# Attention with paged keys on one core: the last of 64 steps written as a function of its own, in two pairs of heads

## The chip, the cores and the metric

The kernel runs on one core of one Trainium2 chip. The metric is the device time of one execution in microseconds (us), as the median of several. In the listings PE is the matrix engine (PEld its weight loads), DVE the vector engine, ACT the scalar engine, POOL the GpSimd engine, SP the engine that issues most transfers.

## What is computed

Two residual layers run one after the other on `x` of shape (8, 128, 512). The first is a linear layer with a low-rank addition. The second is attention with 32 query heads in 8 groups of 4; each group shares one key head and one value head. The keys and values are 512 cached positions fetched through a page table and the 128 new ones.

```
q = rope(rmsnorm(x Wq^T));  k = rope(rmsnorm(x Wk^T));  v = x Wv^T
scores = q [kc, k]^T / sqrt(128), masked;  probs = softmax(scores)   # 128 x 640 per head
o = probs [vc, v]
x = x + concat(o) Wo^T                                               # 512 columns out
```

## The kernel before

The work of the second layer is cut into 64 steps: `group(g, ...)` runs for each of the 8 key heads, and inside it a loop runs over the 8 batch rows `b`. Step `s = 8g + b` treats the 4 query heads of one key head for one batch row. Each engine has its own program (`@block.tensor`, `@block.scalar`, `@block.vector`, `@block.gpsimd`, `@block.sync`), which is written out by hand in the order in which that engine will run it; nothing reorders it. Engines wait for each other on counting semaphores (`pe.wait_ge(...)`, `.then_inc(...)`).

Matrix products keep float32 accuracy by splitting each operand into a rounded part `hi` and a rest `lo`; `split3` issues the three products hi·hi, lo·hi and hi·lo. ACT makes `hi` (a copy that rounds), DVE makes `lo` (`low`, a subtraction).

A step goes as follows. The PE multiplies queries with keys (`scores`, two banks of PSUM `ps_s` per head, so head 2 needs the banks of head 0 back). DVE adds the mask and takes the maximum (`maximum`); ACT takes the exponential and its sum (`exp`); DVE inverts the sum (`inverse`); heads 0 to 2 are then multiplied with it on POOL, head 3 on ACT (`normalise`). The PE turns the 128 x 640 probabilities of the 4 heads in five tiles of 128 keys (`transpose_p`, one bank for the 4 heads of a tile), ACT and DVE split each tile (`split_p`), and the PE multiplies it with the values (`times_v`, five tiles summed into `ps_o`, 512 columns for 4 heads). ACT and DVE split the result (`split_o`). The output product with `Wo` (`project_out`, 512 columns, summed over 4 heads into one bank of `ps_r`) and its addition to the result `acc` (`accumulate`) are done in the next step. Meanwhile the PE computes the next step's queries, keys and values (`project_q`, `project_kv`), which fills the time in which DVE, ACT and POOL work on the softmax.

The last step (`s = 63`) has no next step to project for. Before the change it goes through the same loop with those parts left out. On the PE this order stands in it: scores of heads 0 and 1; the whole output product of step 62; scores of heads 2 and 3; transposes and value products. Behind the loop come the output product of the last step itself, one addition of 128 x 512 and one store (line numbers of the profile: scores, value products and output products are all issued at L286 to L288, transposes of the probabilities at L452, the maximum at L858, exp at L610, POOL's multiplication at L987, ACT's at L615, the hi copies at L623 and L627, the lo subtractions at L724, the addition at L881, the store at L355).

The store of batch row `b` waits for the addition of that row; the program ends when all stores have landed.

Of the kernel before, what the change touches and what calls it, by code (L numbers as in the profile page):

```python
# [20 lines left out]
ALU = mybir.AluOpType  # L21
# [6 lines left out]
P = 128  # L28
# [37 lines left out]
def cond_resid_kernel(nc, x, xT, WT, bias, lora_A, lora_B, wqkv, wo, kv, ident, rope_rows, keys, ints, out):  # L66
    with ExitStack() as ctx:
# [109 lines left out]
        key_pos = wo_raw[:, 0]  # L177
        squares_0 = [rot2[:, h * D:(h + 1) * D] for h in range(1 + REP)]
        squares = [b_all[:, h * D:(h + 1) * D] for h in range(REP)] + [h_all[:]]
        k_bounce = nc.dram_tensor("k_bounce", (2, P, CT, D), F32).ap()  # L180
        kv_quads = kv.rearrange("(r t) n -> r (t n)", t=CT)

# [90 lines left out]
        acc_done = sem("acc_done")  # L273


        block = ctx.enter_context(nc.Block())

        def over_groups(group):
# [13 lines left out]
        def _(sp):  # L292
# [49 lines left out]
            for s in range(HK * B - 3):  # L342
# [7 lines left out]
                    sp.wait_ge(wo_lo_dve, (g + 1) * HALF_O)  # L350
                    sp.dma_start(wo_raw[:], wo[g + 1]).then_inc(wo_in, 16)
                turn_pages(s + 3)
            for b in range(B):
                sp.wait_ge(acc_done, (HK - 1) * B + b + 1)
                sp.dma_start(out[b], acc[:, b]).then_inc(out_done, 16)  # L355
            sp.wait_ge(out_done, 16 * B)


        @block.tensor
        def _(pe):  # L360
# [76 lines left out]
            def project_out():  # L437
                for h in range(REP):
                    mm = split3(pe, ps_r[:, MISC], oT_hi[:, h * P:(h + 1) * P], oT_lo[:, h * P:(h + 1) * P],
                                wo_hi[:, h], wo_lo[:, h], h == 0, h == REP - 1)  # L440
                mm.then_inc(proj_out_done, 1)

            def transpose_p(s, t):
                if t == 0:
                    pe.wait_ge(max_step, (s + 1) * REP)
                for h in range(REP):
                    if t == 0:
                        if h < REP - 1:
                            pe.wait_ge(prob_pool, s * (REP - 1) + h + 1)
                        else:  # L450
                            pe.wait_ge(prob_act, s + 1)
                    mm = pe.transpose(ps_s[:, t % 4, h * P:(h + 1) * P], prob[:, h, t * P:(t + 1) * P], eye[:])  # L452
                mm.then_inc(pT_done, 1)
# [33 lines left out]
            def group(g, first, last):  # L487
                for b in range(B):
                    s = g * B + b
                    project_next = not (last and b == B - 1)  # L490
                    finish_before = not (first and b == 0)
                    bn = (b + 1) % B
                    pe.wait_ge(q_lo, s + 1)
                    scores(s, b, 0)
                    if first and b == 0:
# [39 lines left out]
                        times_v(s, b, t)  # L535

            over_groups(group)
            pe.wait_ge(o_lo, HK * B)
            project_out()


        @block.scalar
        def _(act):
# [83 lines left out]
                nc.scalar.activation(oT_hi[:], ps_o[:], ACT.Copy).then_inc(o_hi, 1)  # L627


            split_xT(0)  # L630
            for k in range(KT):
                act.wait_ge(lw_in[k], 16)
# [26 lines left out]
            def group(g, first, last):  # L659
                for b in range(B):  # L660
                    s = g * B + b
                    project_next = not (last and b == B - 1)
                    bn = (b + 1) % B
                    if not (first and b == 0):
                        split_o(s - 1)
                    if b == 1:
# [40 lines left out]
                        split_wqkv(g + 1, (1,))  # L707

            over_groups(group)
            split_o(HK * B - 1)  # L710


        @block.vector
        def _(dve):
# [160 lines left out]
            def split_o(s):  # L875
                dve.wait_ge(o_hi, s + 1)
                low(oT_lo[:], ps_o[:], oT_hi[:]).then_inc(o_lo, 1)

            def accumulate(s, b):
                dve.wait_ge(proj_out_done, s + 1)  # L880
                v.tensor_tensor(acc[:, b], ps_r[:, MISC], acc[:, b], ALU.add).then_inc(acc_done, 1)  # L881
# [22 lines left out]
            def group(g, first, last):  # L904
                for b in range(B):
                    s = g * B + b
                    project_next = not (last and b == B - 1)
                    finish_before = not (first and b == 0)
                    bn = (b + 1) % B
                    if bn == 0:  # L910
                        split_o(s - 1)
                    maximum(s, b, 0)
# [44 lines left out]
                        split_wqkv(g + 1, (0,))  # L957

            over_groups(group)
            split_o(HK * B - 1)  # L960
            accumulate(HK * B - 1, B - 1)


        @block.gpsimd
        def _(pool):
# [116 lines left out]
            def group(g, first, last):  # L1082
                for b in range(B):
# [3 lines left out]
                    bn = (b + 1) % B  # L1087
                    if s:
                        rms_q(s, b)
                    if project_next:  # L1090
                        if not (first and b == 0):
                            pool.wait_ge(pv_done, s * NT)
                        split_v(s + 1, bn)
# [62 lines left out]
```

## Time and profile before

| | us |
|---|---|
| median of 3 runs (lowest, highest) | 1163.08 (1163.05, 1163.7) |
| the profiled execution's own time | 1162.6 |
| its span in the trace | 1160.7 |
| PE busy | 1133.6 (98%) |
| DVE busy | 890.2 (77%) |
| POOL busy | 828.2 (71%) |
| ACT busy | 804.6 (69%) |

Times inside the trace count from the start of the span. The own time is 1.9 us longer than the span, and the median of the runs is 0.5 us above the own time. The last step begins on the PE at 1136.25 us.

### The profile page before, as it was taken

What the parts mean: (1) busy time and instruction counts of PE and PEld (TensorE: products, weight loads), DVE (VectorE), ACT (ScalarE), POOL (GpSimd) and SP (SyncE); (2) the same over time, 40 slices, a digit from 0 to 9 for tenths busy, and PEclk for the clock granted to TensorE, in tenths of its full rate; (3) what the DMA queues carried; (4) which work ended last, traced back from release to release, by engine and by line L of the source; (5) the groups of instructions that cost most, each with busy time, mean ns of one, the idle gap of its engine ahead of it and who ended that gap; (6) DMA issues with size and microseconds to landing.
All of it is one profiled execution on the core that took longest, in us unless ns stands there. A gap on an engine that the chain in (4) does not pass through costs nothing.

```text
span 1160.7 us, 19903 instructions
## 1 busy us (share of the span) xinstructions
PE 1133.6 (98%) x6636; PEld 992.8 (86%) x6636; DVE 890.2 (77%) x2100; ACT 804.6 (69%) x2081; POOL 828.2 (71%) x1094
## 2 busy tenths in 40 slices
PE   8899999999999999999999999999999999999997
PEld 6578888888888888888888888888888888888886
DVE  6687777877787778777787778877777777887774
ACT  4367767766767777776677667677677766776764
POOL 6867767866777677777678676776777766876661
PEclk9999999999999999999999999999999999999999
DMA  7544321441333432343124323234324422321310
GB/s 246 127 129 108 74 64 46 128 102 45 74 85 84 105 73 58 106 110 73 42 69 126 94 55 73 62 103 109 74 45 120 108 65 48 73 65 46 73 55 28
DMA packets 185661, 97.76 MB, mean 84 GB/s; under 512 B 138324, under 2 KB 171348, under 8 KB 183512
## 3 DMA queue, kind: packets, MB, share of 16 engines
q1 hardware_dynamic: 175688, 62.15, 22.1%
q0 software_dynamic: 9728, 34.08, 10.3%
q8 instruction: 53, 0.87, 0.3%
q14 instruction: 48, 0.39, 0.1%
q10 hardware_dynamic: 144, 0.26, 0.1%
HBM read 77.60 MB, written 18.87 MB: 83 GB/s over the span
## 4 chain that ended last, share of the span: by engine, by line
PE 82%; DVE 8%; ACT 4%; POOL 4%; DMA 1%; issue 1%; SPq 0%; DVEq 0%; POOLq 0%
PE ps_r L286 12%; PE ps_r L287 11%; PE ps_r L288 11%; PE ps_s L452 10%; PE ps_s L286 6%; PE ps_o L286 6%; PE ps_s L287 6%; PE ps_s L288 6%; PE ps_o L288 6%; PE ps_o L287 6%; PE ps_r L419 2%; DVE prob L858 1%; ACT prob L610 1%; POOL rs L993 1%; POOL wqkv_lo L1032 1%; ACT pT_hi L623 1%
## 5 line engine op out<-in xcount | busy, mean ns | idle before, releaser
L610 ACT ACTIVATE prob<-prob,neg_max,rs 128x640 f32<-128x640 f32 x256 | 236.5, 924 | 147.2 <-DVE neg_max L864 147.2
L858 DVE CUSTOM_DVE_ANT_0 prob<-ps_s,mask 128x640 f32<-128x640 f32 x256 | 209.0, 816 | 121.1 <-PE ps_s L288 118.4
L987 POOL TENSOR_SCALAR prob<-prob,inv_sum 128x640 f32<-128x640 f32 x192 | 212.6, 1113 | 65.8 <-DVE inv_sum L869 64.0
L724 DVE TENSOR_TENSOR pT_lo<-ps_s,pT_hi 128x512 fp32r<-128x512 f32 x256 | 164.4, 683 | 24.1 <-ACT pT_hi L623 23.4
L287 PE MATMUL ps_r<-wqkv_lo,x1T_hi 128*128 128x512 f32 (+1 forms) x512 | 173.2, 338 | 0.0
L286 PE MATMUL ps_r<-wqkv_hi,x1T_hi 128*128 128x512 f32 (+1 forms) x512 | 173.2, 338 | 0.0
L288 PE MATMUL ps_r<-wqkv_hi,x1T_lo 128*128 128x512 f32 (+1 forms) x512 | 173.1, 338 | 0.0
L623 ACT ACTIVATE pT_hi<-ps_s 128x512 fp32r<-128x512 f32 x256 | 139.6, 600 | 46.4 <-PE ps_s L452 46.3
L452 PE MATMUL ps_s<-eye,prob 128*128 128x128 f32 x1280 | 164.2, 275 | 5.4 <-ACT prob L615 3.3
L452 PEld LDWEIGHTS ps_s<-eye,prob 128*128 128x128 f32 x1280 | 148.3, 141 | 24.6 <-ACT prob L615 5.2
L286 PE MATMUL ps_s<-kT_hi,qT_hi 128*128 128x320 f32 x512 | 159.0, 311 | 0.3 <-DVE qT_lo L724 0.3
L287 PE MATMUL ps_s<-kT_lo,qT_hi 128*128 128x320 f32 x512 | 158.5, 309 | 0.0
L288 PE MATMUL ps_s<-kT_hi,qT_lo 128*128 128x320 f32 x512 | 158.3, 309 | 0.0
L286 PE MATMUL ps_o<-pT_hi,v_hi 128*128 128x512 f32 x256 | 112.1, 438 | 3.8 <-DVE pT_lo L724 3.8
L288 PEld LDWEIGHTS ps_r<-wqkv_hi,x1T_lo 128*128 128x128 f32 x512 | 96.5, 188 | 11.4
L991 POOL TENSOR_SCALAR ssb<-ss 128x4 f32<-128x4 f32 x64 | 12.7, 198 | 129.7 <-ACT b_all L583 129.0
L286 PEld LDWEIGHTS ps_r<-wqkv_hi,x1T_hi 128*128 128x128 f32 x512 | 96.3, 188 | 9.7 <-issue 0.8
L287 PEld LDWEIGHTS ps_r<-wqkv_lo,x1T_hi 128*128 128x128 f32 x512 | 96.3, 188 | 9.0
L286 PE MATMUL ps_r<-wo_hi,oT_hi 128*128 128x512 f32 x256 | 101.6, 397 | 1.4 <-DVE oT_lo L724 1.4
L286 PEld LDWEIGHTS ps_s<-kT_hi,qT_hi 128*128 128x128 f32 x512 | 96.6, 189 | 6.6 <-issue 0.7
L287 PEld LDWEIGHTS ps_s<-kT_lo,qT_hi 128*128 128x128 f32 x512 | 96.8, 189 | 5.7
L969 POOL DMA_INDIRECT kv_raw<-kv,idx x64 | 73.2, 1143 | 39.7 <-POOL v_lo L982 35.7
(170 smaller groups left out, 2837.3 us busy)
## 6 DMA issues: line engine op xcount, KB each, us to landing
k_bounce<-kv_raw SPq DMA_DIRECT2D x64, 256.0 KB, 2.6
k_blocks<-k_bounce SPq DMA_DIRECT2D x256, 64.0 KB, 4.3
wqkv_raw<-wqkv SPq DMA_DIRECT2D x8, 1536.0 KB, 8.7
wo_raw<-wo SPq DMA_DIRECT2D x8, 1024.0 KB, 6.5
out<-acc SPq DMA_DIRECT2D x8, 256.0 KB, 2.4
wo_raw<-WT SPq DMA_DIRECT2D x4, 256.0 KB, 4.2
acc<-x SPq DMA_DIRECT2D x1, 1024.0 KB, 5.4
kv_raw<-kv,idx POOLq DMA_INDIRECT x64, 5.0
```

Source lines behind the costliest of these rows:

```text
L286: pe.matmul(o, w_hi, m_hi, start=first, stop=False)
L287: pe.matmul(o, w_hi, m_lo, start=False, stop=False)
L288: return pe.matmul(o, w_lo, m_hi, start=False, stop=last)
L419: mm = pe.transpose(ps_r[:, PROJ_KV, h * P:(h + 1) * P], rot[:, h * D:(h + 1) * D], eye[:])
L452: mm = pe.transpose(ps_s[:, t % 4, h * P:(h + 1) * P], prob[:, h, t * P:(t + 1) * P], eye[:])
L610: nc.scalar.activation(prob[:, h], prob[:, h], ACT.Exp, scale=rs[:, b % 2, h:h + 1], bias=neg_max[:, h:h + 1], accum_out=row_sum[:, h:h + ...
L623: nc.scalar.activation(pT_tiles[t][0], ps_s[:, t % 4], ACT.Copy).then_inc(p_hi, 1)
L724: return v.tensor_tensor(dst, whole, hi.bitcast(F32), ALU.subtract)
L858: v.tensor_tensor_reduce(out=prob[:, h].rearrange("p (a n) -> p a n", a=2), in0=ps_s[:, 2 * (h % 2):2 * (h % 2) + 2, 0:NH], in1=mask[:, b] ...
L969: q.indirect_dma_start(out=kv_raw[:, s % 2].rearrange("p t n -> p (t n)"), out_offset=None, in_=kv_quads, in_offset=bass.IndirectOffsetOnA ...
L987: q.tensor_scalar(prob[:, h], prob[:, h], inv_sum[:, h:h + 1], 1.0, ALU.mult, ALU.mult).then_inc(prob_pool, 1)
L991: q.tensor_scalar(ssb[:, 0:REP], ss[:, b % 2, 0:REP], D * EPS, 1.0, ALU.add, ALU.mult).then_inc(ss_q_biased, 1)
```

## The change

The last step leaves the common loop on every engine and gets a `last_step` of its own. The 4 heads are taken as two pairs, `half` 0 (heads 0 and 1) and `half` 1 (heads 2 and 3). Each pair has its own banks for the transposes (`last_bank`: two banks of two key tiles and one of one), its own tiles for the split probabilities (`last_p`) and the split result (`last_o`), both laid into `wqkv_hi` and `wqkv_lo`, and its own bank for the value product (`last_pv`), now 256 columns wide. The output product of step 62 is cut in two: heads 0 and 1 ahead of the scores of heads 2 and 3, the other two behind them. Heads 2 and 3 are normalised on DVE instead of POOL and ACT. The last output product is computed by column halves `c` in two banks (`last_out`), and each half is added and stored by itself.

```diff
+        last_bank = [[ps_r[:, PROJ_Q], ps_r[:, PROJ_KV], ps_s[:, 0]], [ps_s[:, 1], ps_s[:, 2], ps_s[:, 3]]]
+        last_pv = [ps_o[:, 0:PAIR], ps_r[:, PROJ_Q, 0:PAIR]]
+        last_out = [ps_r[:, MISC, 0:PAIR], ps_r[:, PROJ_KV, 0:PAIR]]
+        TILES = [(0, 2), (2, 4), (4, 5)]
...
-            for b in range(B):
+            for b in range(B - 1):
                 sp.wait_ge(acc_done, (HK - 1) * B + b + 1)
                 sp.dma_start(out[b], acc[:, b]).then_inc(out_done, 16)
+            for c in range(2):
+                sp.wait_ge(last_acc, c + 1)
+                sp.dma_start(out[B - 1][:, c * PAIR:(c + 1) * PAIR], acc[:, B - 1, c * PAIR:(c + 1) * PAIR]).then_inc(out_done, 16)
...
+            def last_step(s, b):
+                pe.wait_ge(q_lo, s + 1)
+                scores(s, b, 0)
+                scores(s, b, 1)
+                pe.wait_ge(o_lo, s)
+                for h in (0, 1):
+                    split3(pe, ps_r[:, MISC], oT_hi[:, h * P:(h + 1) * P], oT_lo[:, h * P:(h + 1) * P],
+                           wo_hi[:, h], wo_lo[:, h], h == 0, False)
+                scores(s, b, 2)
+                scores(s, b, 3)
+                for h in (2, 3):
+                    mm = split3(pe, ps_r[:, MISC], oT_hi[:, h * P:(h + 1) * P], oT_lo[:, h * P:(h + 1) * P],
+                                wo_hi[:, h], wo_lo[:, h], False, h == REP - 1)
+                mm.then_inc(proj_out_done, 1)
+                for half in range(2):
+                    if half == 0:
+                        pe.wait_ge(prob_pool, s * (REP - 1) + 2)
+                        pe.wait_ge(max_step, s * REP + 3)
+                    else:
+                        pe.wait_ge(last_norm, 2)
+                        pe.wait_ge(max_step, (s + 1) * REP)
+                    for bank, (t0, t1) in zip(last_bank[half], TILES):
+                        for t in range(t0, t1):
+                            for h in range(2):
+                                n = ((t - t0) * 2 + h) * P
+                                mm = pe.transpose(bank[:, n:n + P], prob[:, 2 * half + h, t * P:(t + 1) * P], eye[:])
+                        mm.then_inc(last_pT[half], 1)
+                pe.wait_ge(vc_ready, (s + 1) * 2)
+                for half in range(2):
+                    for t in range(NT):
+                        pe.wait_ge(last_plo[half], t // 2 + 1)
+                        mm = split3(pe, last_pv[half], v_hi[:, b % 2, t], v_lo[:, b % 2, t],
+                                    last_p[0][half][:, t], last_p[1][half][:, t], t == 0, t == NT - 1)
+                    mm.then_inc(last_pv_done, 1)
+                pe.wait_ge(acc_done, s)
+                for half in range(2):
+                    pe.wait_ge(last_olo, half + 1)
+                    for c in range(2):
+                        n = slice(c * PAIR, (c + 1) * PAIR)
+                        for i in range(2):
+                            h = 2 * half + i
+                            mm = split3(pe, last_out[c], last_o[0][half][:, i * P:(i + 1) * P], last_o[1][half][:, i * P:(i + 1) * P],
+                                        wo_hi[:, h, n], wo_lo[:, h, n], h == 0, h == REP - 1)
+                        if half:
+                            mm.then_inc(last_out_done, 1)
...
+            def last_step(s, b):
+                split_o(s - 1)
+                for h in range(REP):
+                    exp(s, b, h)
+                for half in range(2):
+                    for n, (t0, t1) in enumerate(TILES):
+                        act.wait_ge(last_pT[half], n + 1)
+                        nc.scalar.activation(last_p[0][half][:, t0:t1], last_bank[half][n][:, 0:(t1 - t0) * PAIR].rearrange("p (t n) -> p t n", n=PAIR),
+                                             ACT.Copy).then_inc(last_phi[half], 1)
+                for half in range(2):
+                    act.wait_ge(last_pv_done, half + 1)
+                    nc.scalar.activation(last_o[0][half], last_pv[half], ACT.Copy).then_inc(last_ohi, 1)
...
+            def last_step(s, b):
+                split_o(s - 1)
+                maximum(s, b, 0)
+                maximum(s, b, 1)
+                inverse(s, 0)
+                maximum(s, b, 2)
+                inverse(s, 1)
+                maximum(s, b, 3)
+                inverse(s, 2)
+                dve.wait_ge(invsum_ready, s * REP + 3)
+                v.tensor_scalar(prob[:, 2], prob[:, 2], inv_sum[:, 2:3], None, ALU.mult).then_inc(last_norm, 1)
+                accumulate(s - 1, (b - 1) % B)
+                inverse(s, 3)
+                dve.wait_ge(invsum_ready, (s + 1) * REP)
+                v.tensor_scalar(prob[:, 3], prob[:, 3], inv_sum[:, 3:4], None, ALU.mult).then_inc(last_norm, 1)
+                for half in range(2):
+                    for n, (t0, t1) in enumerate(TILES):
+                        dve.wait_ge(last_phi[half], n + 1)
+                        low(last_p[1][half][:, t0:t1], last_bank[half][n][:, 0:(t1 - t0) * PAIR].rearrange("p (t n) -> p t n", n=PAIR),
+                            last_p[0][half][:, t0:t1]).then_inc(last_plo[half], 1)
+                for half in range(2):
+                    dve.wait_ge(last_ohi, half + 1)
+                    low(last_o[1][half], last_pv[half], last_o[0][half]).then_inc(last_olo, 1)
+                for c in range(2):
+                    dve.wait_ge(last_out_done, c + 1)
+                    v.tensor_tensor(acc[:, b, c * PAIR:(c + 1) * PAIR], last_out[c], acc[:, b, c * PAIR:(c + 1) * PAIR], ALU.add).then_inc(last_acc, 1)
...
+                    if not project_next:
+                        normalise(s, 0)
+                        normalise(s, 1)
+                        return
```

The order that results is shown at three places. In these rows a line number, an operation, out<-in by tile names and the shape stand, and in brackets the semaphores that the row waits for. Lines of the changed kernel are shifted: L308 to L310 there are L286 to L288 before, L523 and L493 transposes, L945, L951 and L956 the maximum, its scaling and the reciprocal, L811 the lo subtraction.

First place, PE, from the scores of head 3 to the first value product of the last step. Before:

```order
L286 MATMUL ps_s<-kT_hi,qT_hi 128x320
L287 MATMUL ps_s<-kT_lo,qT_hi 128x320
L288 MATMUL ps_s<-kT_hi,qT_lo 128x320
L452 MATMUL ps_s<-eye,prob 128x128 [waits prob_pool,max_step]
L452 MATMUL ps_s<-eye,prob 128x128 [waits prob_pool] x2
L452 MATMUL ps_s<-eye,prob 128x128 [waits prob_act]
L452 MATMUL ps_s<-eye,prob 128x128 x12
L286 MATMUL ps_o<-pT_hi,v_hi 128x512 [waits vc_ready,p_lo]
```

The same place of the changed kernel, which begins with head 3's part of the output product of step 62 (it stands behind the scores now):

```order
L308 MATMUL ps_r<-wo_hi,oT_hi 128x512
L309 MATMUL ps_r<-wo_lo,oT_hi 128x512
L310 MATMUL ps_r<-wo_hi,oT_lo 128x512
L493 MATMUL ps_r<-eye,prob 128x128 [waits max_step,prob_pool]
L493 MATMUL ps_r<-eye,prob 128x128 x7
L493 MATMUL ps_s<-eye,prob 128x128 x2
L493 MATMUL ps_s<-eye,prob 128x128 [waits max_step,last_norm]
L493 MATMUL ps_s<-eye,prob 128x128 x9
L308 MATMUL ps_o<-wqkv_hi,v_hi 128x256 [waits last_plo0,vc_ready]
```

Half of the output product moved behind the scores, and all 20 transposes, in two groups of 10 with one wait each, stand ahead of the first value product; before, 16 stood ahead of it and 4 behind it.

Second place, DVE, from the maximum of head 3 to the last work ahead of the split probabilities. Before:

```order
L858 ISA prob,row_max<-ps_s,mask 128x640 [waits scores_done]
L858 ISA row_max 128x1
L864 TENSOR_SCALAR neg_max<-row_max,rs 128x1 [waits max_step]
L869 RECIPROCAL inv_sum<-row_sum 128x1 [waits exp_done] x2
L881 TENSOR_TENSOR acc<-ps_r,acc 128x512 [waits proj_out_done]
```

The same place now, from the reciprocal of head 1 on:

```order
L956 RECIPROCAL inv_sum<-row_sum 128x1 [waits exp_done]
L945 ISA prob,row_max<-ps_s,mask 128x640 [waits scores_done]
L945 ISA row_max 128x1
L951 TENSOR_SCALAR neg_max<-row_max,rs 128x1 [waits max_step]
L956 RECIPROCAL inv_sum<-row_sum 128x1 [waits exp_done]
L976 TENSOR_SCALAR prob<-prob,inv_sum 128x640 [waits invsum_ready]
L995 TENSOR_TENSOR acc<-ps_r,acc 128x512 [waits proj_out_done]
L956 RECIPROCAL inv_sum<-row_sum 128x1 [waits exp_done]
L980 TENSOR_SCALAR prob<-prob,inv_sum 128x640 [waits invsum_ready]
```

The reciprocal of head 1 moved between the maxima of heads 2 and 3, the two multiplications of 128 x 640 are new on DVE, and the addition of step 62 stands between them.

Third place, DVE, from there to the end. Before:

```order
L724 TENSOR_TENSOR pT_lo<-ps_s,pT_hi 128x512 [waits p_hi] x3
L724 TENSOR_TENSOR oT_lo<-ps_s,oT_hi 128x512 [waits p_hi]
L724 TENSOR_TENSOR pT_lo<-ps_s,pT_hi 128x512 [waits p_hi]
L724 TENSOR_TENSOR oT_lo<-ps_o,oT_hi 128x512 [waits o_hi]
L881 TENSOR_TENSOR acc<-ps_r,acc 128x512 [waits proj_out_done]
```

And now:

```order
L811 TENSOR_TENSOR wqkv_lo<-ps_r,wqkv_hi 128x512 [waits last_phi0] x2
L811 TENSOR_TENSOR wqkv_lo<-ps_s,wqkv_hi 128x256 [waits last_phi0]
L811 TENSOR_TENSOR wqkv_lo<-ps_s,wqkv_hi 128x512 [waits last_phi1] x2
L811 TENSOR_TENSOR wqkv_lo<-ps_s,wqkv_hi 128x256 [waits last_phi1]
L811 TENSOR_TENSOR wqkv_lo<-ps_o,wqkv_hi 128x256 [waits last_ohi]
L811 TENSOR_TENSOR wqkv_lo<-ps_r,wqkv_hi 128x256 [waits last_ohi]
L991 TENSOR_TENSOR acc<-ps_r,acc 128x256 [waits last_out_done] x2
```

The same columns are worked on in ten instructions instead of seven: the split of the result and the last addition are cut in two.

## Rows read from the trace of the kernel before

**Rows 1.** The page's chain that ended last, by engine.

```profile
PE 82%; DVE 8%; ACT 4%; POOL 4%; DMA 1%; issue 1%; SPq 0%; DVEq 0%; POOLq 0%
```

**Rows 2.** Last step, timeline: start us, us, instruction; in brackets idle before and releaser.

```profile
1139.41 0.40 PE L286 MATMUL ps_r<-wo_hi,oT_hi 128*128 128x512 f32 x1
...
1140.81 0.31 PE L286 MATMUL ps_s<-kT_hi,qT_hi 128*128 128x320 f32 x1
...
1141.89 0.83 DVE L858 CUSTOM_DVE_ANT_0 prob<-ps_s,mask 128x640 f32<-128x640 f32 x1 [0.89 <-PE ps_s L288]
...
1142.42 0.31 PE L288 MATMUL ps_s<-kT_hi,qT_lo 128*128 128x320 f32 x1
...
1142.89 0.81 DVE L858 CUSTOM_DVE_ANT_0 prob<-ps_s,mask 128x640 f32<-128x640 f32 x1
...
1143.99 0.92 ACT L610 ACTIVATE prob<-prob,neg_max,rs 128x640 f32<-128x640 f32 x1
...
1145.24 0.83 ACT L615 ACTIVATE prob<-prob,inv_sum 128x640 f32<-128x640 f32 x1 [0.23 <-DVE inv_sum L869]
...
1146.12 2.97 PE L452 MATMUL ps_s<-eye,prob 128*128 128x128 f32 x13 [0.63 <-ACT prob L615]
...
1152.62 0.40 PE L288 MATMUL ps_o<-pT_hi,v_lo 128*128 128x512 f32 x1
...
1154.43 0.50 PE L286 MATMUL ps_r<-wo_hi,oT_hi 128*128 128x512 f32 x1 [1.41 <-DVE oT_lo L724]
...
1157.10 0.40 PE L288 MATMUL ps_r<-wo_hi,oT_lo 128*128 128x512 f32 x1
1157.53 0.69 DVE L881 TENSOR_TENSOR acc<-ps_r,acc 128x512 f32<-128x512 f32 x1 [3.16 <-PE ps_r L288]
```

**Rows 3.** Windows of the last step: busy us of each engine, then PEclk, DMA share, GB/s.

```profile
1145.00:1146.00 1.00, 0.33 (x1) 0.14 (x1) 0.75 (x2) 0.77 (x2) 0.11 (x1) 0.74 0.00 0
1146.00:1147.00 1.00, 0.88 (x4) 0.88 (x5) 0.00 (x0) 0.44 (x2) 0.00 (x0) 0.50 0.35 133
...
1148.00:1149.00 1.00, 1.00 (x7) 1.00 (x6) 0.72 (x2) 0.68 (x2) 0.00 (x0) 0.56 0.00 0
```

**Rows 4.** Timeline of the PE one step earlier: short products and the 16 transposes.

```profile
1125.83 0.28 PE L286 MATMUL ps_r<-wqkv_hi,x1T_hi 128*128 128x256 f32 x1
...
1127.13 0.28 PE L288 MATMUL ps_r<-wqkv_hi,x1T_lo 128*128 128x256 f32 x1
...
1130.05 1.91 PE L452 MATMUL ps_s<-eye,prob 128*128 128x128 f32 x16
```

**Rows 5.** Groups by line and shape: busy us, mean ns of one, idle before it.

```profile
L987 POOL TENSOR_SCALAR prob<-prob,inv_sum 128x640 f32<-128x640 f32 x192 | 212.6, 1113 | 65.8 <-DVE inv_sum L869 64.0
...
L785 DVE TENSOR_SCALAR mask<-wo_raw,small_f 128x512 bf16<-128x512 f32 x8 | 4.1, 516 | 0.2
...
L767 DVE TENSOR_SCALAR prob<-prob 128x512 f32<-128x512 f32 x2 | 0.9, 432 | 0.0
...
L724 DVE TENSOR_TENSOR pT_lo<-ps_s,pT_hi 128x512 fp32r<-128x512 f32 x256 | 164.4, 683 | 24.1 <-ACT pT_hi L623 23.4
...
L724 DVE TENSOR_TENSOR v_lo<-ps_r,v_hi 128x128 fp32r<-128x128 f32 x64 | 18.5, 290 | 34.7 <-ACT v_hi L589 34.7
...
L623 ACT ACTIVATE pT_hi<-ps_s 128x512 fp32r<-128x512 f32 x256 | 139.6, 600 | 46.4 <-PE ps_s L452 46.3
...
L589 ACT ACTIVATE v_hi<-ps_r 128x128 fp32r<-128x128 f32 x64 | 17.2, 268 | 0.0
```

**Rows 6.** The last store in windows (columns as in rows 3).

```profile
1159.00:1159.50 0.50, 0.00 (x0) 0.00 (x0) 0.00 (x0) 0.00 (x0) 0.00 (x0) 1.00 0.81 311
1159.50:1160.00 0.50, 0.00 (x0) 0.00 (x0) 0.00 (x0) 0.00 (x0) 0.00 (x0) 1.00 0.57 213
```

**Rows 7.** Timeline of the start of the program, PE.

```profile
15.63 0.80 PE L286 MATMUL ps_r<-wo_hi,pT_hi 128*128 128x512 f32 x1 [2.13 <-DVE pT_lo L724]
```

**Rows 8.** Timeline of SP in an earlier step: four transfers issued back to back.

```profile
1090.00 1.90 SPq L305 DMA_DIRECT2D k_blocks<-k_bounce  x4
```

More of the change, by code:

```diff
@@ L179, in cond_resid_kernel @@
         squares = [b_all[:, h * D:(h + 1) * D] for h in range(REP)] + [h_all[:]]
+        PAIR = 2 * P
+        flat_hi, flat_lo = (t[:, :, :].rearrange("p k n -> p (k n)") for t in (wqkv_hi, wqkv_lo))
+        last_p = [[t[:, half * NT * PAIR:(half + 1) * NT * PAIR].rearrange("p (t n) -> p t n", t=NT) for half in range(2)]
+                  for t in (flat_hi, flat_lo)]
+        last_o = [[t[:, (2 * NT + half) * PAIR:(2 * NT + half + 1) * PAIR] for half in range(2)] for t in (flat_hi, flat_lo)]
+        last_bank = [[ps_r[:, PROJ_Q], ps_r[:, PROJ_KV], ps_s[:, 0]], [ps_s[:, 1], ps_s[:, 2], ps_s[:, 3]]]
+        last_pv = [ps_o[:, 0:PAIR], ps_r[:, PROJ_Q, 0:PAIR]]
+        last_out = [ps_r[:, MISC, 0:PAIR], ps_r[:, PROJ_KV, 0:PAIR]]
+        TILES = [(0, 2), (2, 4), (4, 5)]
         k_bounce = nc.dram_tensor("k_bounce", (2, P, CT, D), F32).ap()
@@ L273, in cond_resid_kernel @@
         acc_done = sem("acc_done")
+        last_norm = sem("last_norm")
+        last_pT = [sem("last_pT0"), sem("last_pT1")]
+        last_phi = [sem("last_phi0"), sem("last_phi1")]
+        last_plo = [sem("last_plo0"), sem("last_plo1")]
+        last_pv_done = sem("last_pv_done")
+        last_ohi = sem("last_ohi")
+        last_olo = sem("last_olo")
+        last_out_done = sem("last_out_done")
+        last_acc = sem("last_acc")
         block = ctx.enter_context(nc.Block())
@@ L352, in _ @@
                 turn_pages(s + 3)
-            for b in range(B):
+            for b in range(B - 1):
                 sp.wait_ge(acc_done, (HK - 1) * B + b + 1)
                 sp.dma_start(out[b], acc[:, b]).then_inc(out_done, 16)
-            sp.wait_ge(out_done, 16 * B)
+            for c in range(2):
+                sp.wait_ge(last_acc, c + 1)
+                sp.dma_start(out[B - 1][:, c * PAIR:(c + 1) * PAIR], acc[:, B - 1, c * PAIR:(c + 1) * PAIR]).then_inc(out_done, 16)
+            sp.wait_ge(out_done, 16 * (B + 1))
         @block.tensor
@@ L492, in group @@
                     bn = (b + 1) % B
+                    if not project_next:
+                        last_step(s, b)
+                        return
                     pe.wait_ge(q_lo, s + 1)
@@ L537, in _ @@
             over_groups(group)
-            pe.wait_ge(o_lo, HK * B)
-            project_out()
         @block.scalar
@@ L663, in group @@
                     bn = (b + 1) % B
+                    if not project_next:
+                        last_step(s, b)
+                        return
                     if not (first and b == 0):
@@ L709, in _ @@
             over_groups(group)
-            split_o(HK * B - 1)
         @block.vector
@@ L909, in group @@
                     bn = (b + 1) % B
+                    if not project_next:
+                        last_step(s, b)
+                        return
                     if bn == 0:
@@ L1089, in group @@
                         rms_q(s, b)
+                    if not project_next:
+                        normalise(s, 0)
+                        normalise(s, 1)
+                        return
                     if project_next:
```

2 lines of the change are left out of this document (removed).

## The prediction

> **What bounds the kernel now.** I read the page's chain first, then the timeline of the last step, then its windows for the clock. In the chain the reader sees a PE kernel: 82% of the span's chain is PE [rows 1]. So a change off the PE's path is worth nothing in the 63 steps in which next-step projections fill the PE. In the last step there are none, and the timeline shows what the PE waits for instead [rows 2]. After the scores of head 3 (last product 1142.42 + 0.31 = 1142.73) it issues three transposes and then waits for ACT's multiplication of head 3 until 1146.12. It waits again after the value product (1152.62 + 0.40 = 1153.02) until 1154.43, for the split of the result. After the output product (1157.10 + 0.40 = 1157.50) come the addition (to 1158.22) and the store, and the span ends at 1160.7. Also the clock: the granted clock falls within 1145 to 1146 and is at 0.50, the level of 1.2 GHz, until it rises within 1148 to 1149 [rows 3]; the 13 transposes from 1146.12 take 2.97 us, 0.23 each, where 16 of them one step earlier took 1.91, 0.12 each [rows 2, 4]. So the last 24 us are a chain of latencies, and only there does the change act.
>
> **The change, part by part.** All steps before the last have the same instructions on every engine. I follow the last one to five points; each compares before with after, and the differences add up to the sum.
>
> *Point 1, the transposes that end the wait for the softmax: 1146.12 before.* With only heads 0 and 1 of the old output product ahead of them, the scores of head 2 start where head 2's part of that product stood, at 1139.41 instead of 1140.81, 1.40 earlier [rows 2]; the banks' wait is over by then, since the maxima of heads 0 and 1 are not moved. Maximum of head 2: 1141.89 − 1.40 = 1140.49. Maximum of head 3: 1.00 behind it before; now the reciprocal of head 1 stands between, an instruction of one column. It costs DVE between nothing and the 0.23 for which ACT waits for one [rows 2]; I take 0.13: 1141.62. From a head's maximum to its exp it took 1.10 (1142.89 to 1143.99), and from the exp to the multiplication 1.25 (1143.99 to 1145.24), the last 0.20 of it the reciprocal [rows 2]. So exp 2 starts at 1141.59 and is summed at 1142.64; head 3's maximum and its scaling hold DVE to about 1142.70, and then come reciprocal and, at 1142.90, the multiplication of head 2.
>
> The multiplication on DVE is not in the trace for this shape. It lies between 0.43 (128 x 512 with constants) and 0.83 (the same 128 x 640 on ACT) [rows 2, 5]. The nearest row is the one with a scalar per partition, 0.516 for 128 x 512. A quarter more columns adds at most 0.13 in proportion; I take half of that, since a fixed part stands in every such time (0.29 at 128 columns against 0.68 at 512 [rows 5]): 0.58. The Trainium skill ("VectorE: DVE Perf Modes", "The perf-mode tier table") says that a float32 tensor-by-scalar operation between SBUF tiles runs two elements a cycle, while two-tensor operations run one. The rows agree: 0.43 against 0.68 at 512 columns [rows 5]. With the fixed term of about 150 cycles that the same page measures (its section on the TRN2 errata), 640 columns come to (150 + 320)/0.96 GHz = 0.49 us, an estimate, by which the sum below would be 0.18 us better.
>
> Then the addition of step 62 (0.69; the PE has by 1142.73 done the same products as before, so it need not be waited for) holds DVE from 1143.43 to 1144.12. This is a new wait: head 3's exp is summed at 1141.62 + 1.10 + 1.05 = 1143.77, so its reciprocal is 0.35 late. Reciprocal 0.20, multiplication 0.58: 1144.90. The second group of 10 transposes starts at 1144.95, against 1146.12: **−1.17**. The bounds of the multiplication, taken twice, move this by −0.3 and +0.5.
>
> The first group does not count. POOL's multiplication of head 1 starts 0.05 behind its reciprocal (1141.72) and takes up to 1.11 beside a busy DVE [rows 5]; from 1142.9 the PE turns heads 0 and 1 (10 times 0.12), and is done at about 1144.1. If POOL were 0.8 slower, this would begin to cost. ACT rounds their three banks behind exp 3, from about 1143.7.
>
> *Point 2, the end of the value product: 1153.02 before, 6.90 behind point 1.* Now: 0.10 for the start after a wait (the first product there shows 0.50, the others 0.40 [rows 2]), 10 transposes of 0.12, 30 products of 256 columns. Twelve such products one step earlier start 1.30 apart over 11 intervals, 0.118 each [rows 4], so twice the number at half the columns costs the PE the same. 0.10 + 1.19 + 3.53 + 0.16 (tail, 0.28 − 0.118) = 4.98, or **−1.92**, of which 13 times 0.11, or 1.4, are the clock that doesn't fall. That is 1149.93. This stands on the lo parts being ready. A split of 256 columns is interpolated from 128 and 512: DVE 0.42 (0.29 and 0.68), ACT 0.38 (0.27 and 0.60) [rows 5]. DVE makes pair 0's three from 1144.90 on: 1145.58, 1146.2, 1146.6; the PE wants them at 1146.24, 1146.9, 1147.6. Pair 1's follow at 1147.2, 1147.8, 1148.2, wanted from 1148.0, 1148.7, 1149.4. The cover is 0.6 everywhere; without it the loss would be one for one.
>
> *Point 3, the end of the output product: 1157.50 before, 4.48 behind point 2.* The 1.41 of waiting is hidden for pair 0 (its value product ends at 1148.2, its split at 1149.05, while the PE multiplies pair 1 until 1149.77). Pair 1's split is ready 0.04 + 0.38 + 0.03 + 0.42 + 0.05 behind point 2, 1150.85; the PE is busy with pair 0's 12 products until 1149.77 + 1.42 = 1151.19. So 24 products follow without a gap: 2.83, the last tail lying behind point 2's tail alike: **−1.65**. If the splits took the price of 512 columns, 0.2 of waiting would come back.
>
> *Point 4, the addition:* 0.72 from the PE's end to DVE's before, 0.04 + 0.42 for 256 columns now: **−0.26**. The addition of the first half lies under the second half's products.
>
> *Point 5, the store:* 1160.7 − 1158.22 = 2.48 from the addition to the end. The data moved in 1159.0 to 1159.8 [rows 6]; half of it is bounded by no gain and by half of that, −0.38. Issue and landing stay. I take **−0.23**.
>
> Sum: −1.17 − 1.92 − 1.65 − 0.26 − 0.23 = −5.23. The profiled execution would go from 1162.6 to 1157.4 us (span 1155.5). The median of the runs is 0.5 above the profiled one: **1157.8 us**, 0.45% faster.
>
> **The rivals.**
>
> *The clock falls in the pieces.* Before, it fell after the PE had done three transposes between 1142.73 and 1145.4, and at the start of the program around a wait of 2.13 us [rows 2, 3, 7]. Now the PE has two holes, 1142.57 to 1142.9 and about 1144.1 to 1144.95, both under 0.9, with dense work about them. That speaks against a fall. If it came once, and cost what it cost before (the 1.4 of point 2), the time would be 1159.2 us. The Trainium skill ("TensorE: Matmul & The Clock Gate", "A second HAM failure mode: psum-queue depth-cycling") tells of a kernel in which short idle times between groups of products alone made the clock swing between its levels. By that rule the pieces of this change could do it; no row of the trace shows a fall behind waits as short as these.
>
> *On the other side: it falls and stays low to the end.* Then everything from 1144.95 on, 1.19 + 3.53 + 2.83 = 7.55 us of PE work, takes up to twice as long (0.23 against 0.12 for transposes), which takes the 5.2 back and 2.3 more: 1165.4, slower by 0.2%. It decides from 5.2 us of such work on. Against it: before, the level rose again while the PE did its transposes from 1146.12 on without a pause [rows 2, 3], and the work here is as dense.
>
> *The change doesn't do what it says at the end: the stores run one behind the other.* If the second half waited until the first, issued 0.7 us earlier, had landed, the end would come about 1.5 us later than the sum says: 1159.3 us. Against it: four transfers are issued on this queue in 1.90 us without waiting for each other [rows 8].
>
> *DVE becomes the bound.* With the multiplication at 0.83 and no gain in the store, 0.5 + 0.23 are lost: 1158.6. This lies in the forecast's own range. To erase the gain, DVE would have to lose 5.2 us in 12 instructions that have 0.6 us of cover; I give that nothing.
>
> **How the numbers follow.** The forecast with its bounds (−0.3 and −0.15 below, +0.5, +0.23 and +0.2 above: 1157.4 to 1158.8): 0.80. One fall of the clock: 0.09. Stores in turn: 0.04. Low to the end: 0.04. Something else: 0.03. The range reaches over the forecast's bounds to the single fall and the stores, and on both sides takes in the spread of the runs (0.65 between lowest and highest before): 1156.7 to 1159.8. This kernel's measurement tells a difference from none from about 0.2% on, 2.3 us. Below 1160.8 are the first three cases and a part of the rest: faster 0.91; within 0.2%: half of the low clock and the rest of the rest, 0.06; slower 0.03.
>
> **What would show it.** In the changed profile the scores of head 2 start at 1139.4 and the second group of transposes near 1144.95, with no fall of the granted clock behind 1142; the PE has no gap over 0.1 us from there to the last product, near 1152.7; the two multiplications on DVE take 0.5 to 0.65; the last addition takes 0.42; the span ends near 1155.5. I am wrong if a window behind 1143 shows 0.50, if a lo part or DVE is named as what the PE waited for between value products, or if the second store lands more than 2.5 us after the last addition.

## The result, and the profile after

The changed kernel runs in 1157.86 us (median of 5 runs, 1156.68 to 1158.12), the one before in 1163.08 (1162.63 to 1163.7): ratio 0.9952, 95% interval 0.9938 to 0.9967, 5.2 us or 0.45% faster. The profiled execution after took 1156.68 us, with a span of 1154.6; before, the span was 1160.7.

Of the 6.1 us between the two spans, 0.51 lie ahead of the last step: its first score product starts at 1136.25 before and at 1135.74 after, though both kernels have the same instructions up to there. So I compare the *tail*, the time from that product to the end of the span: 24.41 us before, 18.84 after, **−5.58**. (Spans are taken to the thousandth, 1160.668 and 1154.573, and differences before rounding. The expectations below use spans rounded to 0.1, so they start from 24.45 and 18.87.) To set a time of after beside one of before, 0.51 is added.

The page's chain that ended last, by engine, answers [rows 1]: the PE's share is down from 82% to 80%.

```profile
PE 80%; DVE 9%; ACT 4%; POOL 4%; DMA 1%; issue 1%; SPq 0%; DVEq 0%; POOLq 0%
```

The timeline of the last step after the change, which answers [rows 2] (start us, us, instruction; in brackets the idle time before it and its releaser):

```profile
1138.89 0.31 PE L308 MATMUL ps_s<-kT_hi,qT_hi 128*128 128x320 f32 x1
...
1139.97 0.82 DVE L945 CUSTOM_DVE_ANT_0 prob<-ps_s,mask 128x640 f32<-128x640 f32 x1 [0.48 <-PE ps_s L310]
...
1141.04 0.80 DVE L945 CUSTOM_DVE_ANT_0 prob<-ps_s,mask 128x640 f32<-128x640 f32 x1
...
1142.34 0.56 DVE L976 TENSOR_SCALAR prob<-prob,inv_sum 128x640 f32<-128x640 f32 x1
1142.81 0.69 DVE L995 TENSOR_TENSOR acc<-ps_r,acc 128x512 f32<-128x512 f32 x1
...
1142.97 0.19 ACT L682 ACTIVATION_READ_ACCUMULATOR prob<-prob,neg_max,rs 128x1 f32 x1
...
1143.41 0.15 DVE L956 RECIPROCAL inv_sum<-row_sum 128x1 f32<-128x1 f32 x1
...
1143.60 0.55 DVE L980 TENSOR_SCALAR prob<-prob,inv_sum 128x640 f32<-128x640 f32 x1
...
1144.21 1.31 PE L493 MATMUL ps_s<-eye,prob 128*128 128x128 f32 x10 [0.82 <-DVE prob L980]
...
1145.27 0.36 PE L308 MATMUL ps_o<-wqkv_hi,v_hi 128*128 128x256 f32 x1
...
1148.82 0.28 PE L310 MATMUL ps_r<-wqkv_hi,v_lo 128*128 128x256 f32 x1
1148.94 0.28 PE L308 MATMUL ps_r<-wo_hi,wqkv_hi 128*128 128x256 f32 x1
...
1151.70 0.28 PE L310 MATMUL ps_r<-wo_hi,wqkv_lo 128*128 128x256 f32 x1
1151.76 1.05 SPq L380 DMA_DIRECT2D out<-acc  x2
1152.02 0.42 DVE L991 TENSOR_TENSOR acc<-ps_r,acc 128x256 f32<-128x256 f32 x1 [0.29 <-PE ps_r L310]
```

The reader is to see one wait of the PE that is left: 0.82 ahead of the second group of transposes. (Ahead of the first group only its weight loads stand idle, for 0.30.) Behind it the value products start at once, and the output products follow them at 1148.94 without the gap of 1.41 that stood at 1154.43 [rows 2]. (The operands of these products are named `wqkv_hi` and `wqkv_lo` because the pieces live in that storage.)

The windows of the last step (busy us of each engine, then PEclk, DMA share, GB/s), which answer [rows 3, 6]:

```profile
1143.00:1144.00 1.00, 0.39 (x4) 0.15 (x2) 0.96 (x3) 1.00 (x4) 0.00 (x0) 1.00 0.00 0
...
1145.00:1146.00 1.00, 1.00 (x11) 1.00 (x10) 1.00 (x3) 1.00 (x3) 0.00 (x0) 1.00 0.11 33
...
1148.00:1149.00 1.00, 1.00 (x11) 1.00 (x10) 0.18 (x1) 0.00 (x0) 0.00 (x0) 1.00 0.00 0
...
1152.00:1153.00 1.00, 0.00 (x0) 0.00 (x0) 0.42 (x1) 0.00 (x0) 0.00 (x0) 1.00 0.37 125
1153.00:1153.50 0.50, 0.00 (x0) 0.00 (x0) 0.00 (x0) 0.00 (x0) 0.00 (x0) 1.00 0.39 133
```

The granted clock is 1.00, the level of 2.4 GHz, in every window from 1141 to 1154, where before it stood at 0.50 between about 1145.5 and 1148.9. PE is busy from 1145 to the last product. The store, at 311 GB/s in one stretch before [rows 6], is now spread: its first half already moves before 1153.

### The profile page after: what moved, and what is told of

Read it like the earlier page. It is cut to its first block, busy times and chain, and to the rows that moved or that the text cites. A ratio compares the mean times of both kernels' runs of the same rounds, so it can differ in the third digit from the quotient of the medians.

```text
span 1154.6 us, 19963 instructions
## 1 busy us (share of the span) xinstructions
PE 1129.3 (98%) x6663; PEld 991.2 (86%) x6663; DVE 891.6 (77%) x2105; ACT 803.5 (70%) x2082; POOL 826.5 (72%) x1093
## 3 DMA queue, kind: packets, MB, share of 16 engines
HBM read 77.60 MB, written 18.87 MB: 84 GB/s over the span
## 4 chain that ended last, share of the span: by engine, by line
PE 80%; DVE 9%; ACT 4%; POOL 4%; DMA 1%; issue 1%; SPq 0%; DVEq 0%; POOLq 0%
PE ps_r L308 11%; PE ps_r L309 11%; PE ps_r L310 11%; PE ps_s L523 10%; PE ps_o L308 6%; PE ps_s L308 6%; PE ps_s L309 6%; PE ps_s L310 6%; PE ps_o L310 6%; PE ps_o L309 6%; PE ps_r L444 2%; DVE prob L945 2%; ACT prob L682 1%; POOL rs L1108 1%; POOL wqkv_lo L1147 1%; ACT pT_hi L695 1%
## 5 line engine op out<-in xcount | busy, mean ns | idle before, releaser
L945 DVE CUSTOM_DVE_ANT_0 prob<-ps_s,mask 128x640 f32<-128x640 f32 x256 | 209.1, 817 | 120.7 <-PE ps_s L310 118.1
L811 DVE TENSOR_TENSOR pT_lo<-ps_s,pT_hi 128x512 fp32r<-128x512 f32 x252 | 161.6, 683 | 21.9 <-ACT pT_hi L695 21.2
L308 PE MATMUL ps_r<-wqkv_hi,x1T_hi 128*128 128x512 f32 (+1 forms) x512 | 173.3, 338 | 0.0
L310 PE MATMUL ps_r<-wqkv_hi,x1T_lo 128*128 128x512 f32 (+1 forms) x512 | 173.1, 338 | 0.0
L695 ACT ACTIVATE pT_hi<-ps_s 128x512 fp32r<-128x512 f32 x252 | 137.1, 600 | 44.8 <-PE ps_s L523 44.7
L523 PEld LDWEIGHTS ps_s<-eye,prob 128*128 128x128 f32 x1260 | 144.8, 140 | 21.2 <-ACT prob L687 4.3
L523 PE MATMUL ps_s<-eye,prob 128*128 128x128 f32 x1260 | 159.9, 273 | 2.8 <-ACT prob L687 2.7
L308 PE MATMUL ps_s<-kT_hi,qT_hi 128*128 128x320 f32 x512 | 158.9, 310 | 0.6 <-DVE row_max L945 0.3
L310 PE MATMUL ps_s<-kT_hi,qT_lo 128*128 128x320 f32 x512 | 158.2, 309 | 0.0
L308 PE MATMUL ps_o<-pT_hi,v_hi 128*128 128x512 f32 x252 | 110.4, 438 | 3.8 <-DVE pT_lo L811 3.8
L310 PEld LDWEIGHTS ps_r<-wqkv_hi,x1T_lo 128*128 128x128 f32 x512 | 96.5, 189 | 11.4
L308 PEld LDWEIGHTS ps_r<-wqkv_hi,x1T_hi 128*128 128x128 f32 x512 | 96.3, 188 | 9.7 <-issue 0.8
L308 PEld LDWEIGHTS ps_s<-kT_hi,qT_hi 128*128 128x128 f32 x512 | 96.5, 189 | 6.9 <-issue 0.7
L308 PE MATMUL ps_r<-wo_hi,oT_hi 128*128 128x512 f32 x252 | 99.9, 397 | 0.0
```

The costliest lines, as they stand in the source:

```text
L308: pe.matmul(o, w_hi, m_hi, start=first, stop=False)
L310: return pe.matmul(o, w_lo, m_hi, start=False, stop=last)
L695: nc.scalar.activation(pT_tiles[t][0], ps_s[:, t % 4], ACT.Copy).then_inc(p_hi, 1)
L811: return v.tensor_tensor(dst, whole, hi.bitcast(F32), ALU.subtract)
L945: v.tensor_tensor_reduce(out=prob[:, h].rearrange("p (a n) -> p a n", a=2), in0=ps_s[:, 2 * (h % 2):2 * (h % 2) + 2, 0:NH], in1=mask[:, b] ...
```

## The experiments

Each run is compared by its tail (before 24.41, after 18.84; the changed kernel profiled a second time, 18.84). Single times are not used: the start of the last step alone differed by 3.7 us between profiles (1134.64 to 1138.31). Most expectations state the theories that the run tells apart.

**1. Does the PE's order alone give the earlier scores?** Before, with only the order of the old output product changed:

```
...
-                        project_out()
+                        project_out(range(REP) if project_next else (0, 1))
...
                     if bn == 0:
-                        pass
+                        if not project_next:
+                            project_out((2, 3))
```

> The kernel before, with one edit on the PE: in the last step heads 2 and 3 of the old output product stand behind the scores of heads 2 and 3. Measured by the tail, from the first score product of the last step to the end of the span: 24.45 us before, 18.87 in the changed kernel. Theory A (the PE's order alone moves the softmax): the maximum of head 2 starts 1.40 us earlier against the first score product, the tail is 23.1 or less. Theory B (DVE's order is needed as well, since before the reciprocal of head 1 stands ahead of that maximum and waits for its exp, done 4.6 us into the step): only 0.9 earlier, tail 23.5 with the clock falling as before, about 22 without.

The tail is 23.72, −0.69, as in theory B with the clock falling. The maximum of head 2 starts 4.66 into the step (before 5.64, after 4.24): 0.98 earlier and not 1.40, since the reciprocal of head 1 stands ahead of it on DVE, and that one waits for ACT's sum. The transposes that end the wait start 1.00 earlier, and then the clock falls, as it did before. DVE and PE timeline, then windows:

```profile
1139.93 0.16 DVE L871 RECIPROCAL inv_sum<-row_sum 128x1 f32<-128x1 f32 x1 [0.82 <-ACT prob L612]
1140.01 0.81 DVE L860 CUSTOM_DVE_ANT_0 prob<-ps_s,mask 128x640 f32<-128x640 f32 x1
...
1143.27 0.33 PE L453 MATMUL ps_s<-eye,prob 128*128 128x128 f32 x1 [0.96 <-POOL prob L989]
1144.22 2.39 PE L453 MATMUL ps_s<-eye,prob 128*128 128x128 f32 x13 [0.62 <-ACT prob L617]
```

```profile
1144.00:1145.00 1.00, 0.78 (x7) 0.78 (x8) 0.00 (x0) 0.58 (x2) 0.00 (x0) 0.97 0.23 88
1145.00:1146.00 1.00, 1.00 (x7) 1.00 (x6) 0.79 (x2) 0.88 (x3) 0.00 (x0) 0.50 0.55 191
```

**2. With DVE's order too.** The kernel of experiment 1, and the maximum of head 2 ahead of the reciprocal of head 1:

```
-                        inverse(s, 1)
+                        if project_next:
+                            inverse(s, 1)
                         maximum(s, b, 2)
+                        if not project_next:
+                            inverse(s, 1)
```

> The same with DVE's order too: maximum of head 2 ahead of the reciprocal of head 1. Theory: the maximum of head 2 1.40 earlier, that of head 3 and ACT's multiplication 1.3 earlier; the tail 23.1 if the clock falls as before, 21.8 if it does not. Nothing else of the change is in it. Rival (the gain of the order is lost again in later waits): 24 or more.

The tail is 22.10, −2.31 (21.8 was expected if the clock stays). Head 2's maximum starts at 4.24 (−1.40), the transposes at 8.53 (−1.34), and this time the clock stays: the 13 transposes take 1.64 instead of 2.97.

```profile
1144.66 0.33 PE L453 MATMUL ps_s<-eye,prob 128*128 128x128 f32 x1 [0.82 <-POOL prob L992]
1145.68 1.64 PE L453 MATMUL ps_s<-eye,prob 128*128 128x128 f32 x13 [0.69 <-ACT prob L617]
...
1153.01 0.50 PE L286 MATMUL ps_r<-wo_hi,oT_hi 128*128 128x512 f32 x1 [1.41 <-DVE oT_lo L726]
```

The window of the transposes:

```profile
1146.00:1147.00 1.00, 1.00 (x12) 1.00 (x10) 0.32 (x1) 0.95 (x2) 0.00 (x0) 1.00 0.69 260
```

The order of two engines, without any pieces, is worth 2.31 of the 5.58: 1.34 by the earlier transposes, the rest, 0.97, behind them, where the clock now stays. What is left are the pieces: the 1.41 for the split of the result is still there.

**3. What does the fall of the clock cost by itself?** Before, with 12 products on the PE where it waits:

```
                     if bn == 0:
-                        pass
+                        for i in range(0 if project_next else 12):
+                            pe.matmul(ps_r[:, PROJ_Q], x1T_hi[:, b, 0], wqkv_hi[:, 0, 0:QW], start=True, stop=True)
```

> The kernel before, with 12 extra products of 512 columns into a free bank while the PE waits for the softmax of the last step (their result is not used). They end before head 3 is multiplied. Theory A (1.4 us of the value product's gain is the clock): granted clock 1.00 throughout, transposes 0.12 each, tail 24.45 - 1.4 = 23.05. Theory B (with the clock up, the split parts end the wait for the first value products): 1.0 saved, 23.4, and the waits name lo parts. Theory C (the clock costs nothing there): 24.45.

The tail is 23.44, as in theory B: the clock costs 0.97, not 1.4. The 13 transposes start where they did before (9.87 into the step) and take 1.64, 1.33 less. But the value product starts only 0.94 sooner behind them, for now its weights wait for the first lo part, which the low clock had covered. PE and its weight loads in the timeline:

```profile
1147.79 1.64 PE L452 MATMUL ps_s<-eye,prob 128*128 128x128 f32 x13 [0.28 <-ACT prob L616]
...
1149.53 0.19 PEld L286 LDWEIGHTS ps_o<-pT_hi,v_hi 128*128 128x128 f32 x1 [0.34 <-DVE pT_lo L725]
```

**4. Is the multiplication on DVE needed?** The changed kernel, with POOL multiplying head 2 and ACT head 3, as before:

```
-                        pe.wait_ge(last_norm, 2)
+                        pe.wait_ge(prob_pool, (s + 1) * (REP - 1))
+                        pe.wait_ge(prob_act, s + 1)
...
                 for h in range(REP):
                     exp(s, b, h)
+                normalise(s, 3)
...
-                v.tensor_scalar(prob[:, 2], prob[:, 2], inv_sum[:, 2:3], None, ALU.mult).then_inc(last_norm, 1)
...
-                v.tensor_scalar(prob[:, 3], prob[:, 3], inv_sum[:, 3:4], None, ALU.mult).then_inc(last_norm, 1)
...
                         normalise(s, 1)
+                        normalise(s, 2)
```

> The changed kernel, with heads 2 and 3 multiplied by POOL and ACT as before and not by DVE. Theory A (what DVE's faster multiplication saves, 0.27, the addition in front of head 3's reciprocal takes): the second group of transposes starts within 0.1 of the changed kernel's 8.5 us into the step, tail 18.9 to 19.1. Theory B (the move to DVE is worth its 0.27 for each of two heads): tail 19.4.

The tail is 19.13, +0.29, near theory A and far from B. Only 0.11 is the later second group (8.58 into the step against 8.47): ACT's price is 0.28 above DVE's (0.83 against 0.55), but DVE, without multiplications, is through with the addition in time, and head 3's reciprocal isn't late any more. The rest is that ACT, busy with head 3, rounds pair 0 later: the first lo part starts at 1144.15, behind the second group's start (1143.74), and the value product comes 1.25 behind the group instead of 1.06.

```profile
1142.61 0.16 DVE L958 RECIPROCAL inv_sum<-row_sum 128x1 f32<-128x1 f32 x1 [0.25 <-ACT prob L683]
1142.81 0.83 ACT L688 ACTIVATE prob<-prob,inv_sum 128x640 f32<-128x640 f32 x1 [0.23 <-DVE inv_sum L958]
1143.55 1.06 ACT L711 ACTIVATE wqkv_hi<-ps_r 128x512 fp32r<-128x512 f32 x2
...
1144.15 0.69 DVE L813 TENSOR_TENSOR wqkv_lo<-ps_r,wqkv_hi 128x512 fp32r<-128x512 f32 x1 [1.38 <-ACT wqkv_hi L711]
...
1144.99 0.36 PE L308 MATMUL ps_o<-wqkv_hi,v_hi 128*128 128x256 f32 x1
```

**5. One store.** The changed kernel, the last output in one transfer behind the second addition:

```
-            for c in range(2):
-                sp.wait_ge(last_acc, c + 1)
-                sp.dma_start(out[B - 1][:, c * PAIR:(c + 1) * PAIR], acc[:, B - 1, c * PAIR:(c + 1) * PAIR]).then_inc(out_done, 16)
-            sp.wait_ge(out_done, 16 * (B + 1))
+            sp.wait_ge(last_acc, 2)
+            sp.dma_start(out[B - 1], acc[:, B - 1]).then_inc(out_done, 16)
+            sp.wait_ge(out_done, 16 * B)
```

> The changed kernel, with one store of the whole last row of results behind both additions in place of two stores of half the columns. Theory A (half the bytes land 0.3 us sooner): tail 18.87 + 0.3 = 19.2. Theory B (issue and landing are fixed, the bytes cost nothing): 18.9.

The tail is 19.15, +0.31, as in theory A: from the end of the last addition (1152.89 + 0.42) to the end of the span (1155.76) it takes 2.45, as before the change (2.45), against 2.13 with two stores.

**6. One wait for both pairs' splits.** The changed kernel, the output product behind the split of both pairs:

```
-                    pe.wait_ge(last_olo, half + 1)
+                    pe.wait_ge(last_olo, 2)
```

> The changed kernel, in which the PE waits for both pairs' split results before it begins the last output product. Theory A (working pair by pair hides the split of the result): the PE stands idle for about 0.9 us between value and output product, tail 18.87 + 1.0 = 19.9. Theory B (the wait is not on the path): 18.9.

The tail is 20.08, +1.25, somewhat more than theory A's 1.0. A gap of 1.02 is back, and the first product behind it takes longer (0.36 against 0.28). The rest is that the last product ahead of the gap now runs out, 0.28, where the next one used to start 0.12 behind its start:

```profile
1149.03 0.36 PE L308 MATMUL ps_r<-wo_hi,wqkv_hi 128*128 128x256 f32 x1 [1.02 <-DVE wqkv_lo L811]
```

**7. The addition of step 62 moved behind the lo parts.** The changed kernel with `accumulate(s - 1, (b - 1) % B)` taken from between the two multiplications and put behind the six lo parts:

> The changed kernel, with the addition of step 62 moved on DVE from ahead of head 3's reciprocal to behind the lo parts. Theory A (the addition holds the reciprocal back): second group of transposes 0.23 earlier, tail 18.64. Theory B (exp of head 3 sets it, or the lo parts end the wait next): 18.87.

The tail is 18.63, −0.21. DVE now waits for head 3's sum, where the sum had waited for DVE, and the second group starts 0.21 earlier, near theory A's 0.23:

```profile
1145.76 0.16 DVE L956 RECIPROCAL inv_sum<-row_sum 128x1 f32<-128x1 f32 x1 [0.29 <-ACT prob L682]
1145.96 0.55 DVE L979 TENSOR_SCALAR prob<-prob,inv_sum 128x640 f32<-128x640 f32 x1
1146.43 0.69 DVE L811 TENSOR_TENSOR wqkv_lo<-ps_r,wqkv_hi 128x512 fp32r<-128x512 f32 x1
```

**8. The second group head by head.** The changed kernel, head 2's five transposes behind its own multiplication, head 3's behind the other:

```
-                        pe.wait_ge(last_norm, 2)
+                        for h in range(2):
+                            pe.wait_ge(last_norm, h + 1)
...
+                                    mm = pe.transpose(bank[:, n:n + P], prob[:, 2 * half + h, t * P:(t + 1) * P], eye[:])
...
```

> The changed kernel, with the transposes of the second pair issued head by head: head 2's five as soon as head 2 is multiplied, in the 0.8 us in which the PE stood idle, then head 3's. Theory A (from the multiplication of head 3 on only PE work sets the end): 0.55 saved, tail 18.3. Theory B (the lo parts of the first pair, made on DVE behind that multiplication, become the wait): 0 to 0.2 saved.

The tail is 18.46, −0.38, where five transposes (5 times 0.11) left the path: between the two theories, and the lo part is the reason, as B has it. The weight loads of head 3's five end at 1143.86, but the value product starts only at 1144.02: its code waits for the first lo part, which DVE ends at 1143.19 + 0.68 = 1143.87.

```profile
1143.19 0.68 DVE L819 TENSOR_TENSOR wqkv_lo<-ps_r,wqkv_hi 128x512 fp32r<-128x512 f32 x1
...
1143.33 0.53 PEld L493 LDWEIGHTS ps_s<-eye,prob 128*128 128x128 f32 x5 [0.51 <-DVE prob L988]
1143.99 0.19 PEld L308 LDWEIGHTS ps_o<-wqkv_hi,v_hi 128*128 128x128 f32 x1
```

**9. Both of the last two,** beside a second run of the changed kernel:

> The changed kernel with both edits: the late addition and the transposes head by head. Theory A: 0.23 + 0.55 saved in the tail, 18.1, and a median about 0.8 us under the changed kernel's. Theory B (lo parts bound): 18.5 or more.

> The changed kernel again, on the same chip: tail 18.87 within 0.05, which says what a tail of one profile is worth; time within 1157 to 1158.5.

The tail is 18.25, −0.59, the sum of what the two gave alone (−0.21 and −0.38), between the 18.1 of theory A and the 18.5 of B. The end of the first lo part (1144.82 + 0.68 = 1145.50) again lies just ahead of the value product (1145.65), as in experiment 8; the late addition brings that lo part forward by the same 0.21. The second run of the changed kernel gives the same tail as the first within 0.01; its median is 0.04 under the range that was expected for it. In time the two can't be told apart: 1156.88 us (1155.28 to 1157.06, 5 runs; ratio 0.9944, 0.993 to 0.9958) against 1156.96 (1156.8 to 1158.45; ratio 0.9953, 0.9939 to 0.9967), beside 1162.91 for the kernel before (9 runs, 1161.09 to 1164.61). So 0.59 us is shown in the profiles, and lost in the spread of the runs.

## Why the prediction came out, and where it did not

The time, 1157.86, is 0.06 from the predicted 1157.8. But the sum is −5.58 against −5.23 when the tails are compared: point 1 is 0.23 off, points 2 and 5 are 0.09 and 0.08 off. That the medians agree so closely is luck: the profiled execution was forecast at 1157.4 and took 1156.68, and the median lies 1.2 above it, where 0.5 was assumed.

**Point 1** (predicted −1.17, measured −1.40: the second group 8.47 into the step, 9.87 before). The scores of head 2 came at 1138.89, which is 1139.40 in the times of before, as said; both orders are needed for that to reach the softmax (experiments 1, 2). What failed is the size of the new wait on DVE, put at 0.35. Exp 3 was summed at 1142.97 + 0.19 = 1143.16 and its reciprocal started at 1143.41, of which the hand-over alone is 0.03 (experiment 7: 1145.73 to 1145.76): the wait is 0.22, and taking it away gave 0.21. I had put DVE's instructions end to end, and with a slip: 1142.90 + 0.58 is 1143.48 and not 1143.43, so by its own terms point 1 was −1.12 and the sum −5.18. In the rows the addition starts at 1142.81 while the multiplication lasts to 1142.90, and the reciprocal 0.60 behind the addition of 0.69. The multiplication itself took 0.555 and 0.553 (predicted 0.58). By group and form:

```profile
L976 DVE TENSOR_SCALAR prob<-prob,inv_sum x1: 555/555/555, 1142.3 to 1142.3; 128x640 f32<-128x640 f32 x1
```

The Trainium skill ("VectorE: DVE Perf Modes", "The perf-mode tier table" and the section on the TRN2 errata) led to an estimate of 0.49 us for this instruction; the row says 0.555, and the value taken from the nearest rows was the closer.

**Point 2** (−1.92; measured −2.01: the value product ends at 1149.10, 4.89 behind point 1). The total held, its parts did not. "1.4 are the clock that doesn't fall" was wrong: experiment 3 gives 0.97. The other 1.04 are the pieces: 10 transposes behind point 1 instead of 17, 7 times 0.11 or 0.77, and a wait for the first lo part of about 0.3 (0.34 of idle weight loads in experiment 3), which the prediction hadn't seen because before the change the low clock covered it. In the changed kernel the lo parts had their cover, as said: the first one ends at 1144.06 + 0.68 = 1144.74, 0.53 ahead of its use (predicted 0.6). Experiments 8 and 9 use this cover up.

**Point 3** (−1.65; measured −1.60). The last product ends at 1151.98, 2.88 behind point 2. Taking the cover of pair 0 away costs 1.25 (experiment 6).

**Points 4 and 5** (−0.26 and −0.23; measured −0.26 and −0.31). The addition takes 0.42. The store takes 2.13 from there; −0.31 lies inside the bounds of nothing to −0.38, and experiment 5 gives it back.

**The rivals.** *The clock falls once, or stays low*: it did not fall, with one hole of 0.82 in the PE's work in the changed kernel. But the margin is thin: in experiment 1 it fell behind holes of 0.96 and 0.62 with a single transpose between them, in experiment 2 it stayed with 0.82 and 0.69 in the same place. The length of one hole does not decide it: behind the single hole of 1.41 ahead of the output product the clock stays at 1.00 (before and experiments 1 to 3), and so it does behind 1.02 in experiment 6 and 0.93 in experiment 4. So the first rival was nearer than its chance of 0.09 makes it look; its price of 1.4 was too high: 0.97 by experiment 3, and from the start of the transposes to the end of the value product experiment 1 takes 7.20 and experiment 2 5.92, 1.28 apart. The Trainium skill ("TensorE: Matmul & The Clock Gate", "A second HAM failure mode: psum-queue depth-cycling") tells of a kernel in which frequent short idle times between groups of products swing the clock. The changed kernel, with its hole of 0.82, shows no such swing; experiment 1 shows one fall behind its holes of 0.96 and 0.62. *Stores one behind the other*: SP issued both in 1.05 us, and two stores end sooner than one. *DVE the bound*: in part true, as the wait in point 1 shows, worth 0.22. POOL beside DVE took 0.80 and 0.81, not 1.11 (which is the mean of rows 5 and no upper bound); nothing hung on it. The chances have a slip too: the three cases below 1160.8 add to 0.93, and faster was given 0.91.

Why does the last step begin up to 3.7 us earlier or later from one profile to the next? The traces show what goes with it: the granted clock at the start of the program. In the windows 14 to 21 and 54 to 68 us it was 1.00 and 0.76 in six profiles, the changed kernel's two among them (start of the last step 1134.64 to 1135.85); 0.76 and 0.76 before and in experiment 2 (1136.25 and 1137.15); 1.00 and 0.63 in experiments 5 and 9 (1136.61 and 1136.71); 0.76 and 0.63 in experiments 3 and 7 (1137.92 and 1138.31). The more of the start ran at the lower level, the later the last step, and the 0.51 between before and after fits in. No run here isolates this, and up to 1.2 us within one group stay open.

## What to carry to other kernels

In the last step of a pipeline nothing covers a latency: follow it wait by wait, and look for order first (2.31 of 5.58 us came from two moved pieces of work, 0.97 of it behind the transposes, where the clock now stayed up, but only 0.69 from one of them alone), then for pieces that let one half's hand-over lie under the other half's work (the 1.41). A clock that falls costs less than its slow instructions show, when it covers a wait: keep the engine busy in an experiment and read what comes out. And a gain of 0.3 us can be shown in a profile aligned to the step it is in long before it can be shown in the time.

## What the runs showed of the hardware

- The granted clock fell behind two PE holes of 0.96 and 0.62 us and stayed at 1.00 behind two of 0.82 and 0.69, in the same code but for the order of one maximum and one reciprocal on DVE. Behind one hole alone it stayed at 1.00 even with 1.41 us (before).
- An instruction on DVE that does not need the one ahead can start before that one is recorded as ended: 0.09 us for a lo part behind a multiplication (1144.06 against 1143.60 + 0.55).
- The last store in two halves ended 0.31 us sooner behind the last addition than in one (2.13 against 2.45), both halves issued within 1.05 us.
